# The second load of x in two parts and the first store of y in three

**Profile.** One profiled execution on the slowest core, in us unless ns is written; L12 is line 12 of the kernel. 1 busy time (PEld: TensorE's weight loads), 2 busy tenths in 40 slices (PEclk: granted clock), 3 DMA queues, 4 the chain that ended last, 5 costly groups with the idle time before them and its releaser, 6 DMA issues.

```text
span 106.8 us, 1163 instructions
## 1 busy us (share of the span) xinstructions
PE 60.6 (57%) x504; PEld 27.1 (25%) x504; DVE 3.9 (4%) x5; ACT 39.3 (37%) x44; POOL 2.1 (2%) x11
## 2 busy tenths in 40 slices
PE   0069001991009959999999997799999700000000
PEld 0069000450004524333334654333333100000000
DVE  0007400000000010000000001000000000000000
ACT  4000000000000016999999200499999960000000
POOL 5200000000000000000000000000000000000000
PEclk9999975599755999999999999999999965555555
DMA  3999979997999699988978999899979999999940
GB/s 69 391 522 491 430 307 491 491 491 298 430 491 491 292 445 491 491 368 368 482 321 367 459 428 474 367 459 443 443 334 427 486 427 445 419 443 459 459 183 15
DMA packets 1442, 43.21 MB, mean 405 GB/s; under 512 B 160, under 2 KB 160, under 8 KB 160
## 3 DMA queue, kind: packets, MB, share of 16 engines
q1 hardware_dynamic: 1440, 43.18, 95.3%
HBM read 22.28 MB, written 20.89 MB: 404 GB/s over the span
## 4 chain that ended last, share of the span: by engine, by line
PE 31%; DMA 28%; ACT 18%; ACTq 1%; DVE 1%; SPq 1%; issue 1%
DMA x_sb<-x 28%; ACT x_sb L183 16%; PE logits_ps L153 16%; PE logits_ps L136 14%; PE logits_ps L143 1%; ACT y_sb L183 1%; ACT h_sb L178 1%; ACTq L34 1%; DVE partial_sb L168 1%; SPq L89 0%; SPq L83 0%; ACTq L177 0%
## 5 line engine op out<-in xcount | busy, mean ns | idle before, releaser
L153 PE MATMUL logits_ps<-wT_sb,h_sb 32*128 32x512 f32 x160 | 33.9, 634 | 1.5 <-ACT h_sb L178 1.2
L136 PE MATMUL logits_ps<-x_sb,wb_sb 128*32 128x256 f32 x320 | 20.9, 425 | 15.2 <-DMA x_sb<-x 15.2
L183 ACT ACTIVATE y_sb<-logits_ps 128x1024 f32<-128x1024 f32 x20 | 18.4, 1124 | 1.2 <-PE logits_ps L153 1.2
L183 ACT ACTIVATE x_sb<-logits_ps 128x1024 f32<-128x1024 f32 x20 | 18.4, 1124 | 1.2 <-PE logits_ps L153 1.2
L153 PEld LDWEIGHTS logits_ps<-wT_sb,h_sb 32*128 32x128 f32 x160 | 11.5, 183 | 23.1 <-ACT x_sb L183 10.3
L136 PEld LDWEIGHTS logits_ps<-x_sb,wb_sb 128*32 128x32 f32 x320 | 10.8, 122 | 25.4 <-DMA x_sb<-x 16.1
L178 ACT ACTIVATE h_sb<-logits_ps,wb_sb 128x256 f32<-128x256 f32 x2 | 0.9, 474 | 43.3 <-PE logits_ps L143 43.3
L124 PE MATMUL logits_ps<-ident,wb_sb 128*128 128x128 f32 x20 | 4.5, 422 | 6.3 <-DMA wb_sb<-wb 6.3
L124 PEld LDWEIGHTS logits_ps<-ident,wb_sb 128*128 128x128 f32 x20 | 4.1, 227 | 6.3 <-issue 6.3
L163 DVE COPY wT_sb<-logits_ps 128x1024 f32<-128x1024 f32 (+1 forms) x3 | 3.0, 1043 | 8.8 <-PE logits_ps L124 8.8
L168 DVE COPY partial_sb<-logits_ps 128x256 f32<-128x256 f32 x2 | 0.9, 426 | 53.6 <-PE logits_ps L136 53.6
(11 more groups left out here) (1 smaller groups left out, 0.1 us busy)
## 6 DMA issues: line engine op xcount, KB each, us to landing
x_sb<-x SPq DMA_DIRECT2D x4, 5120.0 KB, 19.7
y<-y_sb SPq DMA_DIRECT2D x2, 5101.0 KB, 21.1
y<-x_sb SPq DMA_DIRECT2D x1, 5101.0 KB, 19.2
y<-x_sb SPq DMA_DIRECT2D x1, 3053.0 KB, 16.2
y<-x_sb SPq DMA_DIRECT2D x1, 2048.0 KB, 14.4
wb_sb<-wb SPq DMA_DIRECT2D x1, 1280.5 KB, 5.4
```

The costliest lines, as they stand in the source:

```text
L136: step = nc.tensor.matmul(partial_ps[g * D:(g + 1) * D, :], wb_sb[:, t * D:(t + 1) * D], x_sb[:, t * HB:(t + 1) * HB], start=t < GROUPS, s ...
L153: step = nc.tensor.matmul(logits_ps[:, n % PAIR_BUFFERS, i, :], h_sb[rows, b * P:(b + 1) * P], wT_sb[rows, j * BANK:(j + 1) * BANK], start ...
L183: nc.scalar.activation(y_home[half][:, b, m * PAIR * BANK:(m + 1) * PAIR * BANK], logits_ps[:, n % PAIR_BUFFERS, :, :], ACT.Sigmoid).then_ ...
```

**Starting point.**

| what | value |
|---|---|
| time, median of 3 | 108.32 us |
| the profiled execution's own time | 108.54 us |
| its span | 106.8 us |
| PE busy | 60.6 us (57%) |
| ACT busy | 39.3 us (37%) |
| bytes moved | 43.21 MB, mean 405 GB/s |
| queue q1, share of 16 DMA engines | 95.3% |

**Task.**

```python
h = jax.nn.sigmoid(x @ w + b)        # x 512 x 10202, w 10202 x 32, b 32, all f32
y_pred = jax.nn.sigmoid(h @ w.T)     # 512 x 10202
```

**Change tried.** The loads: the second half of x is three loads, of tiles 0 to 39, 40 to 71 and 72 to 79, where the last has 8 KB rows; the first half is still two. The third semaphore is raised in advance for the half that has no third load, and the matmuls wait for tiles 72 to 79 apart. The stores: the first 128 rows of the first half's y go out as three stores, with rows of 8 KB, 8 KB and 24 KB, each as soon as its columns are through ScalarE.

```diff
-CUTS = [0, 40, TILES]
+
+CUTS = [0, 40, 72, TILES]
...
-PIECES = [[[(0, STRIPS)], [(0, STRIPS)]], [[(0, 2), (2, STRIPS)], [(0, STRIPS)]]]
+PIECES = [[[(0, 1), (1, 2), (2, STRIPS)], [(0, STRIPS)]], [[(0, 2), (2, STRIPS)], [(0, STRIPS)]]]
...
             sp.dma_start(wb_sb[:, :], wb[:, :]).then_inc(w_loaded, 16)
-            for half in range(HALVES):
-                for c in range(CHUNKS):
+
+            sp.sem_inc(x_loaded[CHUNKS - 1], 16 * (HALVES - 1))
+            for half in range(HALVES):
+                chunks = CHUNKS if half == HALVES - 1 else CHUNKS - 1
+                for c in range(chunks):
                     if half > 0:
                         sp.wait_ge(x_used, (half - 1) * CHUNKS + c + 1)
-                    begin, end = CUTS[c] * HB, CUTS[c + 1] * HB
+                    begin, end = CUTS[c] * HB, (CUTS[c + 1] if c < chunks - 1 else TILES) * HB
                     sp.dma_start(x_sb[:, begin:end], x[half, :, begin:end]).then_inc(x_loaded[c], 16)
```

**Outcome.** Run time went up by 0.58%.

| | before | after |
|---|---|---|
| time, median | 108.22 us (107.70 to 108.44, 7 runs) | 108.81 us (108.45 to 108.83, 7 runs) |
| ratio, 95% interval | | 1.0058 (1.0032 to 1.0084) |
| span of the profiled execution | 106.8 us | 107.0 us |
| its own time | 108.54 us | 108.83 us |

In a second session the change came out at 1.0037 (1.0011 to 1.0062). The mean of the two ratios is 1.0047, or 0.5 us: the change makes the kernel slower, by a little.

The account below looks back on a forecast made before the run. The prediction took the DMA engines to bound the kernel: 108.3 us, less 0.8 us won at the switch from x loads to y stores, plus 0.1 us for small rows, gave 107.6 us, with 106.6 to 108.9 us in 8 of 10 cases.

Parts of the forecast that it names:

- What bounds the kernel: From about 3 to 102 us the DMA engines have no real idle stretch and bound the kernel.
- One product there: After the last store's issue at 87.2 us: its 5.1 MB at some 440 GB/s take 11.7 us, the rest is backlog.
- Where time is lost: At 50 to 57 us, where x loads end and y's first store begins: 353 GB/s against 432, 1.3 us lost.
- What loses it: At 50 to 57 us, engines ahead of the others meet the store issued at 50.35 us with nothing queued.
- the 1.3 us: Time lost at 50 to 57 us by 353 instead of 432 GB/s; 0.8 us of it was taken as won.
- The price of the rows: 24 more row packets per engine from the split load and stores, put at 0.1 us in all.
- The rival for slower: Dip at 50 to 57 us stays; each 8 added packets per engine cost 0.4 us, 109.6 us; slower by over 0.5%: 0.19.
- TensorE gains nothing by the separate load of the last tiles: Second half of x: undivided load lands at 57.9 us, its tiles are wanted from about 61.4 us; no gain.

**Why the prediction was wrong.**

The "stretch" below is the time, summed per DMA engine, by which rows on their way while loads of x give way to the first store of y (about 50 to 58 us) took longer than rows of their size usually do.

Forecast were 107.6 us, a gain of 0.6 us; the kernel took 108.81 us beside 108.22, a loss of 0.6 us in the first session and 0.4 us by the ratio in a second.

**What bounds the kernel: right.** The 16 DMA engines are busy from the first load to the end of the last store. In the trace after the change TensorE and ScalarE released the last store 1.3 us later than in the trace before, and it landed only 0.2 us later. At the 27.05 bytes per ns and engine of a 40 KB row the 43.2 MB take 99.8 us. (One product there was off without weight: 5101 KB are 5.22 MB, which at 440 GB/s take 11.9 us and not 11.7.)

The Trainium skill ("DMA: Bandwidth & Descriptors", "Specifications") gives a fabric ceiling of 435 GB/s; 16 engines at 27.05 bytes per ns are 433 GB/s here, so the trace agrees. An estimate from that ceiling would be 43.2 MB / 435 GB/s = 99 us.

**Where time is lost: right. What loses it: wrong, and this is the step that failed.** The prediction read the 353 GB/s at 50 to 57 us as engines that have finished x and meet "nothing queued", and expected an earlier store to win back 0.8 us of the 1.3 us. Its own numbers spoke against that: the store was issued at 50.35 us and x was to be moved by about 52 us, so the store was queued before any engine could run dry. In the trace before, the first row of y started at 54.42 us, and no engine was idle in the stretch.

The loss is about 1 us per engine by which the last rows of x take longer: of the kernel before, 19 rows of 40 KB bear nearly all of 0.99 us per engine, and the first rows of y bear none. A DMA share of 0.96 in that window had said so (the 0.76 of one slice of 1.5 us, as long as a row, is a beat of the rows, with 1.26 in the slice before it): a starved queue would have shown as a low share, as after 102 us, where 77 GB/s come with 0.18, and not as busy engines that move little. The slice of 52.5 to 54 us and the end of the kernel before (last columns: TensorE clock, DMA share, GB/s):

```profile
52.50:54.00 1.50, 1.50 (x8) 0.31 (x6) 0.00 (x0) 1.50 (x3) 0.00 (x0) 1.00 1.26 339
...
102.00:106.80 4.80, 0.00 (x0) 0.00 (x0) 0.00 (x0) 0.00 (x0) 0.00 (x0) 0.50 0.18 77
```

And an earlier store does not remove this stretch. It was 1.03 us before, and 1.22 and 0.98 us in the two traces of the change. With the split store alone, the early issue of its parts and their issue together at the old moment gave 108.44 (ratio 1.0013) and 108.50 us (1.0030), whose difference is within the noise of some 0.4 us: the 0.8 us are not there.

**What a store issued later does.** The stretch is longest when a store stands in the queue well before the last x rows end. The kernel before with nothing changed but its first store held for one more activation (0.92 us) took 107.89 us beside 108.11, a ratio of 0.9959 (0.9928 to 0.9990), and the change with its three stores held likewise 0.9994 (0.9974 to 1.0015) instead of 1.0037 and 1.0058. The two traces had a stretch of 0.53 and 0.26 us, and in the first of them all x had landed 0.44 us and all of y 0.46 us earlier than before (mean engine). So around 50 us the moment of issue works on the time with the sign opposite to the forecast. An issue at 43 to 44 us is no worse than one at 50.35 us as far as the runs tell: stretches of 0.80 to 1.22 us beside 0.88 to 1.03 us. What in the queued store makes the rows of x longer stays open. It is not rows of y already on their way: at least three of the longer rows of x had ended before the first row of y started.

The Trainium skill ("DMA: Bandwidth & Descriptors", "Two DMAs through the same engine are not ordered") says that an engine's descriptors start in order but are pipelined, its read and write sides being separate queues. Rows of x that take longer when a store stands behind them agree with an overlap of that kind; no run here shows the overlap itself.

**The price of the rows: right in kind, too small.** It was put at 0.1 us for 24 more rows per engine. By the median time of the packets (8, 24, 32 and 40 KB rows take 0.309, 0.907, 1.213 and 1.51 us) it is 8 x (0.309 + 0.309 + 0.907 - 1.509) + 8 x (0.309 + 1.213 - 1.514) = 0.19 us. 64 more rows on each engine, placed away from the switch from reading to writing, cost 0.55 us by the ratio 1.0051 (1.0030 to 1.0073), where 64 x 8 ns are 0.5 us. The same 24 rows and three transfers as in the change, put away from the switch, had the ratio 1.0020 (0.9991 to 1.0049).

The Trainium skill ("DMA: Bandwidth & Descriptors", "Why small descriptors are slow (HBM only)") names a fixed overhead of about 3 cycles per packet inside an engine; the trace agrees in kind, with 8 ns per row whatever its size, and no run shows what these 8 ns are made of.

**The rival for slower: its side was right, its price wrong.** It had the dip belong to the switch from reading to writing and stay, which it did, and each 8 added rows cost the loss at 78 to 84 us, for 109.6 us in all. It took 0.4 us for 8 more rows per engine from the 401 GB/s at 78 to 84 us. That was a reading fault (and the prediction's "426 to 442 GB/s everywhere but at one place" passes over this window): in a window of 6 us one row more or less on all engines is 0.65 MB, or 109 GB/s, and the window shows such beats as rate. By the landings in the trace before, the two stores with 16 KB and 24 KB rows together took the mean engine 12.20 us (78.12 to 90.32 us), the undivided stores ahead of them and behind them 12.13 and 12.08 us. So 8 rows more cost about 0.1 us and not 0.4.

**TensorE gains nothing by the separate load of the last tiles: not contradicted.** In the trace after the change it ran the matmuls on the second half of x through in 8.81 us without a wait, as it did before, and the load split alone gave 1.0007 (0.9982 to 1.0032).

**The main cause of the outcome.** A DMA-bound kernel was given 24 more row packets per engine, 0.19 us, and the early issue that was to pay for them won nothing: the stretch it was meant to shorten was 1.03 us before and 1.22 and 0.98 us after. That is why the gain failed to come. The loss itself is accounted for in part. Its mean over the two sessions is 0.5 us, with an interval of about 0.2 us to either side. In the first pair of traces the mean engine ended 0.56 us later: 0.19 us for the rows, 0.19 us more stretch, 0.05 us idle, and 0.13 us that no row accounts for. In the second trace of the change it ended 0.23 us later, which is about the rows alone. Whether the changed kernel as a rule pays more than its rows is open: the difference between the change and the kernel before was 0.0035 in the ratio with the stores held and 0.0047 without, which can't be told apart. The range of 106.6 to 108.9 us held the time, but the direction was wrong.

**What to carry to other kernels.**

When the DMA engines bound the kernel, look first at whether a dip in GB/s comes with a low share (the queue was empty) or with a full one (rows took longer); issuing earlier is meant for the first, and with the second it won nothing here. Splitting transfers of some 40 KB rows cost about 8 ns per added row on each engine here, and can pay only if something waits for the part. A store queued behind the last loads of a stream can slow these loads: here issuing it about 1 us later, at 51.35 instead of 50.35 us in the traces, with the first row of y at 54.1 us, was worth 0.4% (0.1 to 0.7%).

**What was not expected of the hardware.**

Rows of x in flight take about 1 us longer per engine in total when the queue goes on with a store that was issued by 50.9 us, and the loss shrank from 1.03 to 0.24 us as the store was issued from 50.35 to 51.68 us of the span. From one load to the next, and from one store to the next, there is no such loss: they follow at 12.1 us, which is 8 x 1.51 us.

One engine is about 1.5 us behind the others from the second load of x on (30.19 us against a mean of 28.63 us before, 30.28 against 28.57 us after), and the last engine ends 2.2 and 1.9 us after the mean. During that load the queue of instructions moves one of its two packets of 16 KB, which takes 0.98 us, and the row of x that starts as it ends takes 2.02 us instead of 1.51. The two together are 0.98 + 0.51 = 1.49 us. So it looks as if fetching instructions sets back the engine that does it, and the kernel ends with its last engine; the times fit, but no run tested it. The second such packet falls into the time of the stretch in the trace before (52.6 us) and behind it in the trace with the store held (55.7 us); at 1.5 us on one engine of 16 that would be 0.1 us for the mean engine, of the 0.44 us by which x landed earlier there.

The Trainium skill ("Runtime: NRT & Kernel Launch", "Instruction fetch mechanics") says that instruction memory is refilled in blocks of 16 KiB through a DMA queue of the sequencer; the trace agrees, with two packets and 0.03 MB on queue q8.
